# Earlier token loads in the sweep, two bank pairs for the local attention's results, and FFN transposes between blocks of products

### What is the reference?

```python
def attn(x):                       # x is already normalized
    v = x @ w_v + b_v
    wq, wk = split(x @ w_wqk + b_wqk)          # local: windows of 64 tokens
    wattn = softmax(wq wk^T * 64**-0.5 + w_bias)     # per window and head
    q, k = split(x @ w_qk + b_qk)              # global: all 8192 tokens
    attn = softmax(q k^T + g_bias)
    return (wattn v + attn v) @ w_out + b_out

def ffn(x):                        # x is already normalized
    x_prev = x shifted by one token
    xr = mu_r * x + (1 - mu_r) * x_prev
    xk = mu_k * x + (1 - mu_k) * x_prev
    r = sigmoid(xr @ W_r.T)
    return r * (square(relu(xk @ W_k.T)) @ W_v.T)

x = x + attn(layernorm(x))
x = x + ffn(layernorm(x))
```

### What does the change do?

SyncE loads group G+3 and stores the transposed tokens of group G+1 before it waits for the values of group G. The values for the local attention go to two buffers in turn. In the local attention the results go to banks 4 and 5 or 6 and 7 in turn, and the scores always to banks 2 and 3. In the FFN the transposes of the next group, their copies on ScalarE, and the mixes for the next group's keys stand between the second and the third of the four blocks.

```diff
-        vwst = PT[:, 0:4096].rearrange("p (b m) -> p b m", b=4)
+        vwst = [PT[:, 0:4096].rearrange("p (b m) -> p b m", b=4),
+                AO[:, 9216:13312].rearrange("p (b m) -> p b m", b=4)]
...
 # sync_program
-            for G in range(NG):
+            def load_x(G):
+                e.wait_ge(s_nrm, 4 * (G - 2) + 4)
+                e.dma_start(out=xs[G % 2], in_=g["x_all"][512 * G:512 * (G + 1), :].rearrange(
+                    "(b p) m -> p b m", p=128)).then_inc(s_x[G % 2], 16)
+
+            def store_xT(G):
                 e.wait_ge(s_xe, 4 * G + 4)
                 e.dma_start(out=xT_d[G].rearrange("p (c t) -> p c t", c=8), in_=xT[G % 2]
                             ).then_inc(s_xst[G % 2], 16)
-                if G + 2 < NG:
-                    e.wait_ge(s_nrm, 4 * G + 4)
-                    e.dma_start(out=xs[G % 2],
-                                in_=g["x_all"][512 * (G + 2):512 * (G + 3), :].rearrange(
-                                    "(b p) m -> p b m", p=128)).then_inc(s_x[G % 2], 16)
+
+            load_x(2)
+            store_xT(0)
+            for G in range(NG):
+                if G + 3 < NG:
+                    load_x(G + 3)
+                if G + 1 < NG:
+                    store_xT(G + 1)
                 e.wait_ge(s_ve, 4 * G + 4)
                 e.dma_start(
                     out=vP_d.rearrange("c p (b m) -> p c b m", m=128)[:, :, 4 * G:4 * G + 4, :],
                     in_=vst[G % 2]).then_inc(s_vst[G % 2], 16)
                 if G < 5:
-                    e.wait_ge(s_vwe, 4 * G + 4 if G < 4 else 17)
-                    e.dma_start(out=vw_d[G].rearrange("p (b m) -> p b m", b=4)[:, 0:(4 if G < 4 else 1), :],
-                                in_=vwst[:, 0:(4 if G < 4 else 1), :]).then_inc(s_vwst, 16)
+                    nb = 4 if G < 4 else 1
+                    e.wait_ge(s_vwe, 4 * G + nb)
+                    e.dma_start(out=vw_d[G].rearrange("p (b m) -> p b m", b=4)[:, 0:nb, :],
+                                in_=vwst[G % 2][:, 0:nb, :]).then_inc(s_vwst[G % 2], 16)
...
 # vector_program, local attention
+            e.wait_ge(s_vwst[1], 16 * 2)
...
-                e.reciprocal(out=recw[:, 0:cols], in_=bank(7)[:, 0:cols]).then_inc(s_wrc, 1)
+                e.reciprocal(out=recw[:, 0:cols], in_=bank(5 + 2 * (u % 2))[:, 0:cols]).then_inc(s_wrc, 1)
...
-                e.tensor_tensor(out=out, in0=bank(6)[:, 0:cols].rearrange("p (c t) -> p c t", c=c),
+                e.tensor_tensor(out=out, in0=bank(4 + 2 * (u % 2))[:, 0:cols].rearrange("p (c t) -> p c t", c=c),
...
 # vector_program, FFN blocks
-                    if G < 3:
-                        for cc in (2 * b, 2 * b + 1):
+                    if G < 3 and b >= 2:
+                        for cc in range(4 * b - 8, 4 * b - 4):
                             mix(16 + 16 * G + cc, G + 1, cc, False)
...
 # tensor_program, w_scores
-                if u >= 2:
-                    e.wait_ge(s_wex, u - 1)
-                if u < 2:
+                if u > 0:
+                    e.wait_ge(s_wex, u)
+                if u == 0:
...
-                            out = bank(2 + 2 * (u % 2) + h)[:, 128 * k:128 * (k + 1)]
+                            out = bank(2 + h)[:, 128 * k:128 * (k + 1)]
...
 # tensor_program, w_values
-                if u > 0:
-                    e.wait_ge(s_wno, u)
+                if u > 1:
+                    e.wait_ge(s_wno, u - 1)
...
-                            i = e.matmul(bank(6 + what)[64 * h:64 * h + 64, nq * k:nq * (k + 1)],
+                            i = e.matmul(bank(4 + 2 * (u % 2) + what)[64 * h:64 * h + 64, nq * k:nq * (k + 1)],
...
 # tensor_program, ffn_rv and its caller
-                e.wait_ge(s_x1, min(4 * G + 9, 17))
...
+                    if b < 2:
+                        e.wait_ge(s_x1, min(4 * G + 8 + b, 17))
+                    if b == 2 and G < 3:
+                        flip(G + 1)
...
-                    flip(G + 1)
                 ffn_rv(G)
...
 # scalar_program, sweep
-                    if G > 0:
-                        e.wait_ge(s_vwst, 16 * G)
+                    if G > 1:
+                        e.wait_ge(s_vwst[G % 2], 16 * (G // 2))
...
 # scalar_program, FFN blocks
-                    flip(G + 1)
                 for b in range(4):
                     k = 4 * G + b
+                    if b == 2 and G < 3:
+                        flip(G + 1)
...
-                    if G < 3:
-                        for cc in (2 * b, 2 * b + 1):
+                    if G < 3 and b >= 2:
+                        for cc in range(4 * b - 8, 4 * b - 4):
                             prev(16 + 16 * G + cc, G + 1, cc, False)
```

More of the change, by code:

```diff
@@ L151, in build_program @@
         s_vst = [sem("s_vst0"), sem("s_vst1")]
-        s_vwst = sem("s_vwst")
+        s_vwst = [sem("s_vwst0"), sem("s_vwst1")]
         s_cm, s_cst = sem("s_cm"), sem("s_cst")
@@ L220, in sync_program @@
                 if G < 5:
-                    e.wait_ge(s_vwe, 4 * G + 4 if G < 4 else 17)
-                    e.dma_start(out=vw_d[G].rearrange("p (b m) -> p b m", b=4)[:, 0:(4 if G < 4 else 1), :],
-                                in_=vwst[:, 0:(4 if G < 4 else 1), :]).then_inc(s_vwst, 16)
+                    nb = 4 if G < 4 else 1
+                    e.wait_ge(s_vwe, 4 * G + nb)
+                    e.dma_start(out=vw_d[G].rearrange("p (b m) -> p b m", b=4)[:, 0:nb, :],
+                                in_=vwst[G % 2][:, 0:nb, :]).then_inc(s_vwst[G % 2], 16)
             e.wait_ge(s_xst[0], 16 * 8)
             e.wait_ge(s_xst[1], 16 * 8)
-            e.wait_ge(s_vwst, 16 * 5)
+            e.wait_ge(s_vwst[0], 16 * 3)
+            e.wait_ge(s_vwst[1], 16 * 2)
             e.wait_ge(s_vm, 64)
@@ L963, in scalar_program @@
                         e.wait_ge(s_ve, n + 1)
-                        e.activation(out=vwst[:, b, :], in_=bank(4 + 2 * (n % 2), 2), func=AF.Copy
+                        e.activation(out=vwst[G % 2][:, b, :], in_=bank(4 + 2 * (n % 2), 2), func=AF.Copy
                                      ).then_inc(s_vwe, 1)
@@ L995, in w_exp @@
                             out=PW[u % 2][c:c + 64, :, c:c + 64],
-                            in_=bank(2 + 2 * (u % 2), 2)[c:c + 64, :].rearrange(
+                            in_=bank(2, 2)[c:c + 64, :].rearrange(
                                 "p (h t) -> p h t", h=8)[:, :, c:c + 64],
```

### Where does the old version spend its time?

One profiled execution on the slowest core, in us unless ns is written; L12 is line 12 of the kernel. 1 busy time (PEld: TensorE's weight loads), 2 busy tenths in 40 slices (PEclk: granted clock), 3 DMA queues, 4 the chain that ended last, 5 costly groups with the idle time before them and its releaser, 6 DMA issues.

```text
span 3248.1 us, 75959 instructions; the slowest of 8 cores (3223.6 to 3248.1 us)
## 1 busy us (share of the span) xinstructions
PE 2625.3 (81%) x29547; PEld 1044.7 (32%) x29620; DVE 888.3 (27%) x1172; ACT 2299.2 (71%) x2970; POOL 89.4 (3%) x111
## 2 busy tenths in 40 slices
PE   4667778768888888888888898888888887876888
PEld 2323333333332332333333233333333322222333
DVE  4344552671111111111121111111212110106654
ACT  2211112447999899899989989989998999992332
POOL 2000000000000000000000000000000030001110
PEclk9888889979999999999999999999999999998899
DMA  8645455105221222122122112112212231003111
GB/s 177 170 124 156 156 149 150 53 10 126 93 77 43 80 80 79 52 81 79 46 87 79 53 68 78 66 67 79 79 53 80 80 87 33 2 2 52 52 52 52
DMA packets 66362, 258.44 MB, mean 80 GB/s; under 512 B 8674, under 2 KB 25186, under 8 KB 47076
## 3 DMA queue, kind: packets, MB, share of 16 engines
q1 hardware_dynamic: 53060, 232.02, 21.1%
q0 software_dynamic: 12960, 21.57, 4.3%
HBM read 228.73 MB, written 46.40 MB: 85 GB/s over the span
## 4 chain that ended last, share of the span: by engine, by line
ACT 35%; PE 31%; issue 15%; DMA 8%; DVE 8%; ACTq 1%; SPq 1%; DVEq 0%
ACT PT L1021 34%; DMA XS<-x_all 7%; PE PS L733 7%; PE PS L751 5%; PE PS L783 3%; DVE MI L428 3%; PE PS L760 2%; PE PS L879 2%; DVE bst L319 2%; PE PS L846 2%; PE PS L615 2%; PE PS L896 2%; PE PS L659 2%; PE PS L904 2%; DVE ST L401 1%
## 5 line engine op out<-in xcount | busy, mean ns | idle before, releaser
L1021 ACT ACTIVATE PT<-PS 128x820 bf16<-128x820 f32 x2560 | 2009.1, 851 | 183.4 <-PE PS L733 145.5
L733 PE MATMUL PS<-QT,KT 64*128 64x410 bf16 x5120 | 868.6, 340 | 306.2 <-ACT PT L1021 298.0
L751 PE MATMUL PS<-PT,VP 128*32 128x410 bf16 x10240 | 681.1, 343 | 7.3 <-DVE MI L448 5.2
L733 PEld LDWEIGHTS PS<-QT,KT 64*128 64x128 bf16 x5120 | 282.7, 93 | 1051.4 <-issue 1043.8
L760 PE MATMUL PS<-PT,eg 128*1 128x410 bf16 x5120 | 442.3, 335 | 0.0
L478 DVE TENSOR_SCALAR KT<-PS,bias_s 128x512 bf16<-128x512 f32 x112 | 84.1, 751 | 957.0 <-PE PS L783 957.0
L615 PE MATMUL PS<-VP,XT 128*128 128x512 bf16 x1008 | 255.8, 415 | 99.3 <-DVE ST L401 60.0
L783 PE MATMUL PS<-XT,XS 128*32 128x512 bf16 x3584 | 271.1, 378 | 0.0
L751 PEld LDWEIGHTS PS<-PT,VP 128*32 128x32 bf16 x10240 | 155.3, 94 | 249.4 <-issue 249.4
L615 PEld LDWEIGHTS PS<-VP,XT 128*128 128x128 bf16 x1024 | 106.3, 105 | 246.5 <-issue 147.0
L448 DVE COPY MI<-PS 128x410 f32<-128x410 f32 x40 | 23.3, 583 | 521.7 <-PE PS L760 521.7
(11 more groups left out here) (103 smaller groups left out, 1430.3 us busy)
## 6 DMA issues: line engine op xcount, KB each, us to landing
XT<-xT_d SPq DMA_DIRECT2D x116, 1024.0 KB, 4.8
XS<-x_all SPq DMA_DIRECT2D x16, 2048.0 KB, 15.1
xT_d<-XT SPq DMA_DIRECT2D x16, 1024.0 KB, 10.1
vP_d<-ST SPq DMA_DIRECT2D x16, 1024.0 KB, 7.0
VP<-vP_d SPq DMA_DIRECT2D x8, 2048.0 KB, 7.8
XS<-x_all SPq DMA_DIRECT2D x16, 512.0 KB, 3.9
y<-XS SPq DMA_DIRECT2D x16, 512.0 KB, 2.6
vw_d<-PT SPq DMA_DIRECT2D x4, 1024.0 KB, 11.2
```

The source lines that it names most:

```text
L733: i = e.matmul(bank(2 * (n % 2) + h)[:, 0:CW], KT[r:r + 64, k0:k0 + 128], QT[r:r + 64, q0:q0 + CW], start=True, stop=True, tile_position=( ...
L751: e.matmul(bank(4)[32 * q:32 * q + 32, 0:CW], VP[:, v0:v0 + 32], PT[:, p0:p0 + CW], start=(j == 0), stop=(j == NJ - 1), tile_position=(0, ...
L1021: e.activation(out=PT[:, 2 * CW * slot:2 * CW * (slot + 1)].rearrange("p (h t) -> p h t", h=2), in_=bank(2 * (n % 2), 2).rearrange("p (h t ...
```

### What were the times without the change?

| | before |
|---|---|
| median of 3 runs | 3246.31 us |
| profiled execution | 3249.71 us |
| its span on the slowest core | 3248.1 us |
| TensorE matmuls busy | 2625.3 us (81%) |
| ScalarE busy | 2299.2 us (71%) |
| VectorE busy | 888.3 us (27%) |
| transfers, mean over the span | 80 GB/s |

### Faster or slower?

New time over old: 0.9645, so faster.

After the change the kernel takes 3147.19 us (median of 5 runs, 3124.19 to 3230.73) beside 3256.98 us before (5 runs); the ratio is 0.9645, 95% interval [0.9605, 0.9685], about 115 us (0.0355 x 3257). Runs in which the cores of one die were slowed stand in the medians and ranges, and not in the ratios. The profiled execution took 3124.19 us, its span on the slowest core 3122.7 us.

A forecast was written before the change was run, and what follows sets the result against it. The prediction held the middle, attention over all tokens, paced by ScalarE's exponentials and untouched; savings around it, 85 + 28 + 12 = 125 us, take 3246 to 3121 us, between 3070 and 3180, with chance 0.95 of faster.

The forecast's parts named there:

- 85 us in the sweep: Sweep: about 22 us a group instead of about 27, 85 us saved in all, a little under the terms' 95.
- 28 us in the local attention: Local attention: two pairs of banks remove TensorE's 36.6 us wait for product, reciprocal and normalization; 28 us net.
- 12 us in the FFN: FFN: about 18 us less waiting of transposes for the second norm, about 6 us more of the keys; net 12 us.
- The main cause: Sweep: loading tokens one group earlier takes TensorE's 60.0 us of waits to near 10.
- the second buffer: Sweep, groups storing local-attention values: a single buffer holds up ScalarE's copies, costing TensorE 38.4 us; a second saves about 20.
- the slow matmuls: Sweep: matmuls at twice their spacing behind TensorE's waits; the earlier load gives back some 25 us of them.
- VectorE's work orders the group: Sweep: once the waits are cut, VectorE's work sets the group's time, about 22 us.
- The scores' lost pair of banks: Local attention: scores lose their second pair and wait for an exponential that ends behind two projections.
- The two terms: FFN: transposes wait about 18 us less of 24.1 for the second norm; the keys' 26.2 us wait lengthens by about 6.

### Why was the prediction right in sum, and where a step of it failed?

The forecast was 3121 us, 125 us less than before, from 85 us in the sweep, 28 us in the local attention and 12 us in the FFN. The ratio measured is 0.9645 [0.9605, 0.9685], about 115 us.

**The main cause held.** The kernel became faster mainly because the sweep's load of tokens is issued a whole group of 512 tokens earlier. With the order of the sweep's transfers changed alone, everything else as before, the ratio to the kernel before was 0.9753 [0.9695, 0.9811], about 80 us. The mechanism was as forecast: VectorE's statistics waited 104.6 us for tokens, and TensorE stood behind VectorE; the lead grew from 14 to 33 us, and this wait is gone. The Trainium skill, "Trainium Kernel Development and Optimization", section Best Practices, asks for double buffers so that transfers overlap compute. In this trace two buffers were not enough: the tokens had two before and after, and the time came from where the load stood among the waits of the issuing engine.

**The step that failed is the second buffer.** The prediction put 38.4 us of TensorE's waits behind ScalarE's copies of the values down to "a single buffer" and counted 20 us for a second one. With the second buffer alone the ratio was 0.9974 [0.9946, 1.0002] and 35.0 us of that wait stayed; with the early loads alone it fell to 7.1 us, single buffer and all. The copies were the last link of a chain that began with the late tokens: tokens, statistics, VectorE's eviction of values, ScalarE's copy, TensorE. The second buffer matters only once the loads are early: with them and the single buffer one group still took 32.6 us where its neighbours took 26 to 27 us. From the first keys to the last, the mean of the cores was 366.5 us with the early loads alone and 363.8 us with the whole change, about 3 us less.

**A second step failed: the slow matmuls did not speed up, they moved.** The prediction counted 25 us back from matmuls that ran at twice their spacing behind TensorE's waits. TensorE's busy time in the sweep stayed (319.3 and 320.2 us on one core): the value products took 31.1 us less, the keys 21.0 us and the transposes 10.6 us more, and the granted clock of the sweep is 0.88 before and after. Now TensorE waits around the transposes, 1.96 us for VectorE and 1.43 us for ScalarE in the group shown, and the 8 matmuls of the keys behind them run at a granted clock of 0.50, in 3.62 us instead of 1.89 us. That is most of why a group of 512 tokens takes 23.9 us where about 22 us was forecast. VectorE's work orders the group, as forecast, but not alone: with half of its statistics left out, 2.6 us less, a group took 20.4 us, and 1.4 us of the gain came from keys that ran at the full rate again in two groups of three.

**The sweep of 85 us is nearly met by some luck.** In the mean of the eight cores it shortened by 70.0 us (433.8 to 363.8 us from the first keys to the last). But the metric is the slowest core. Before, the cores' spans differed by 24.5 us (3223.6 to 3248.1 us) in the profile, after by 10.3 us (3112.4 to 3122.7 us): the slowest core gained 125.4 us, the mean of the cores 116.2 us. The prediction had no term for this.

**Local attention: 28 us forecast, 20.6 us measured.** The loop of product, reciprocal and normalization through one pair of banks was broken as forecast, except at the end. On one core TensorE's wait for it fell from 37.1 to 12.2 us, not to nothing, and all that is left lies in the last units, where the projections shrink to 2 or 64 columns or are done: there VectorE's reciprocal and normalization, 3.36 and 0.69 us, set the pace, 4.26 us a unit where it was 5.54 us. The projections' wait for their tokens rose from 24.9 to 29.1 us. The scores' lost pair of banks costs nothing that shows: the scores wait 0.3 us for the exponential after the change.

**FFN: 12 us forecast, 18.3 us measured.** The two terms were right: the transposes wait 18.6 us less for the norm (24.1 to 5.5 us) where 18 was forecast, the keys 4.9 us more (25.8 to 30.7 us) where 6 was. With 2.2 us more of waiting for ScalarE's copies this nets 11.5 us. Left out were 6.8 us of TensorE's busy time, 4.6 us of them from the transposes: behind products without a wait they run at a granted clock of 1.00, behind the former wait at 0.50, and their median falls from 314 to 219 ns.

With only the local attention and the FFN changed the ratio was 0.9923 [0.9877, 0.9968], and both stages were as short as with the whole change; they do not depend on the sweep.

### What carries over to other kernels?

Where one engine issues all transfers in program order, put each load at the point where its buffer comes free, ahead of waits that have nothing to do with it. Follow a wait back through every engine before a buffer is blamed: a copy that ends last may only stand at the end of a chain that a late load began, and the first wait of that chain, here VectorE's for the tokens, is the one to mend. When a wait goes, look for the next pace, and count what TensorE's rate does behind the short waits that are left: slow matmuls can move instead of going.

### What did the runs show of the hardware that was not expected?

Waits of 1.96 and 1.43 us, with 1.23 us of transposes between them and 1.86 us behind, were followed by matmuls at half rate, 0.45 us each for the 8 of the keys at a granted clock of 0.50, against 0.22 us at 1.00 for the products behind them. Leaving out 2.6 us of VectorE's work a group, which took the first of these waits to 0.23 us, put the keys at 1.00 in two groups of three and brought the sweep's granted clock from 0.88 to 0.96; what sets the third group apart is not shown.

With early loads the cores lay closer together. In the runs that stand in the ratios, the cores' spans differed by 8.3 to 15.2 us with the transfers' order changed alone (three runs), by 18.6 to 36.5 us with only the second buffer (six), and by 16.2 to 44.5 us in the kernel before (ten). The whole change had 10.3, 13.2 and 34.2 us, so the load is not all of it; why late loads spread the cores is not shown.
